# Causal attention in a pre-norm layer: probabilities transposed by DMAs of the SP queue instead of TensorE

## The edit

The transposes on TensorE, their PSUM bank and the copies on VectorE are gone. In their place the SP queue issues one transposing DMA for each query tile, from `pbuf` straight into `pt_hi` or `pt_lo`, once VectorE has scaled the tile and the earlier product with V has read the target. The exponential of slot k, which writes `pbuf[k % 2]`, waits until the DMAs of slot k - 2 have landed, and the product with V waits for the DMAs of its slots. On TensorE a slot's fills now follow its scores directly. The SP queue also loads the residual rows: four of these loads stand together ahead of the DMAs of slot 68, the others come after the last slot.

```diff
--- before.py
+++ after.py
@@ -38,19 +38,9 @@
     return 256 * (j + 1)
 
 
-def t_parts(k):
-
-    first, *rest = QT[k % 5]
-    n = 2 * first + 2
-    parts = [[(first, 0, 0, min(8, n))]]
-    if n > 8:
-        parts.append([(first, 0, 8, n - 8)] + [(j, width(first), 0, 2 * j + 2) for j in rest])
-    return parts
-
-
-
-PB = [sum(len(t_parts(i)) for i in range(k)) for k in range(NSLOT + 1)]
-CB = [sum(len(p) for i in range(k) for p in t_parts(i)) for k in range(NSLOT + 1)]
+def moved(k):
+
+    return sum(len(QT[i % 5]) for i in range(k % 2, k + 1, 2))
 
 
 
@@ -163,7 +153,8 @@
         ln_tr, ln_ev = sem("ln_transposed"), sem("ln_evacuated")
         pj_mm, pj_ev = sem("proj_mm"), sem("proj_ev")
         s_mm, s_mx, s_ex, s_rc, s_sc = (sem(n) for n in ("s_mm", "s_max", "s_exp", "s_rcp", "s_scaled"))
-        p_tr, p_ev = sem("p_transposed"), sem("p_evacuated")
+
+        pt_mv = [sem(f"p_moved{i}") for i in range(2)]
         av_mm, av_ev = sem("av_mm"), sem("av_ev")
         bo_ad, o_mm, o_ev = sem("bo_added"), sem("o_mm"), sem("o_ev")
         gu_cv = sem("gu_converted")
@@ -234,6 +225,24 @@
             return sm(10 + 4 * (k % 2) + i)
 
 
+        def load_res(s, tt):
+            s.dma_start(out=xa[:, tt * 2048:(tt + 1) * 2048],
+                        in_=x_in.ap()[tt * 256:tt * 256 + 128, :]).then_inc(rl[tt], 16)
+
+        def move_p(s, k):
+
+            h, c0 = k // 5, 0
+            for i, j in enumerate(QT[k % 5]):
+                s.wait_ge(s_sc, TB[k] + i + 1)
+                n = 2 * j + 2
+                src, j0 = (pt_hi, 4) if j >= 4 else (pt_lo, 0)
+                if h:
+
+                    s.wait_ge(av_mm, 2 * h - 1 if j >= 4 else 2 * h)
+                dst = src[:, 0:n * 512].rearrange("p (a b) -> p a b", a=n, b=512)[:, :, (j - j0) * 128:(j - j0 + 1) * 128]
+                s.dma_start_transpose(out=dst, in_=pbuf[k % 2][:, c0:c0 + width(j)]).then_inc(pt_mv[k % 2], 16)
+                c0 += width(j)
+
         def sp_program(s):
             s.dma_start(out=IDT.ap(), in_=id_in.ap()).then_inc(c_id, 16)
             for i in range(NT):
@@ -248,16 +257,18 @@
                     s.dma_start(out=MSK.ap(), in_=mask_in.ap()).then_inc(c_msk, 16)
                     s.dma_start(out=SGP.ap(), in_=sg_in.ap()).then_inc(c_sg, 16)
                     s.dma_start(out=SUP.ap(), in_=su_in.ap()).then_inc(c_su, 16)
-            for tt in range(NO):
-
-                if tt < 2:
+            for k in range(NSLOT):
+                if k == 68:
+
                     s.wait_ge(pj_mm, PJ[("v", 3, 15)] + 1)
-                elif tt < 4:
                     s.wait_ge(av_mm, 2 * 12)
-                else:
-                    s.wait_ge(av_mm, 2 * H)
-                s.dma_start(out=xa[:, tt * 2048:(tt + 1) * 2048],
-                            in_=x_in.ap()[tt * 256:tt * 256 + 128, :]).then_inc(rl[tt], 16)
+                    for tt in range(4):
+                        load_res(s, tt)
+                move_p(s, k)
+
+            s.wait_ge(av_mm, 2 * H)
+            for tt in range(4, NO):
+                load_res(s, tt)
             for n in range(32):
                 dm, tt = n // 8, n % 8
                 s.wait_ge(d_ev, 96 + n + 1)
@@ -381,24 +392,6 @@
                 v.tensor_scalar_mul(p, p, row_rcp(k, i)).then_inc(s_sc, 1)
                 c0 += width(j)
 
-        def dve_copy_p(v, k, part):
-            h = k // 5
-            v.wait_ge(p_tr, PB[k] + part + 1)
-            col = 0
-            for j, _, kt0, n in t_parts(k)[part]:
-                src = bank16(4)[:, col * 128:(col + n) * 128].rearrange("p (a b) -> p a b", a=n, b=128)
-                if j >= 4:
-
-                    if h:
-                        v.wait_ge(av_mm, 2 * h - 1)
-                    dst = pt_hi[:, kt0 * 512:(kt0 + n) * 512].rearrange("p (a b) -> p a b", a=n, b=512)[:, :, (j - 4) * 128:(j - 3) * 128]
-                else:
-                    if h:
-                        v.wait_ge(av_mm, 2 * h)
-                    dst = pt_lo[:, kt0 * 512:(kt0 + n) * 512].rearrange("p (a b) -> p a b", a=n, b=512)[:, :, j * 128:(j + 1) * 128]
-                v.tensor_copy(dst, src).then_inc(p_ev, 1)
-                col += n
-
         def dve_o(v, dm, tt):
             n = dm * 8 + tt
             v.wait_ge(o_mm, n + 1)
@@ -466,15 +459,9 @@
                     v.tensor_scalar_mul(BQS.ap(), BQS.ap(), SCL).then_inc(bqk_set, 1)
                     v.wait_ge(c_bk, 16)
                     v.tensor_scalar_mul(BKS.ap(), BKS.ap(), SCL).then_inc(bqk_set, 1)
-            for k in range(NSLOT + 1):
-                if k < NSLOT:
-                    dve_max(v, k)
-                if k:
-                    dve_copy_p(v, k - 1, 0)
-                if k < NSLOT:
-                    dve_scale(v, k)
-                if k and len(t_parts(k - 1)) > 1:
-                    dve_copy_p(v, k - 1, 1)
+            for k in range(NSLOT):
+                dve_max(v, k)
+                dve_scale(v, k)
             for dm in range(4):
                 for tt in range(NO):
                     dve_o(v, dm, tt)
@@ -530,6 +517,9 @@
 
         def act_exp(a, k):
             a.wait_ge(s_mx, TB[k + 1])
+            if k >= 2:
+
+                a.wait_ge(pt_mv[k % 2], 16 * moved(k - 2))
             c0 = 0
             for i, j in enumerate(QT[k % 5]):
                 a.activation(pbuf[k % 2][:, c0:c0 + width(j)], psf[:, c0:c0 + width(j)], AF.Exp,
@@ -640,23 +630,11 @@
                 c0 = c1
             m.then_inc(s_mm, 1)
 
-        def pe_tr(t, k, part):
-
-            t.wait_ge(s_sc, TB[k] + 1 if part == 0 else TB[k + 1])
-            done = CB[k] + sum(len(p) for p in t_parts(k)[:part])
-            if done:
-                t.wait_ge(p_ev, done)
-            col = 0
-            for j, c0, kt0, n in t_parts(k)[part]:
-                for kt in range(kt0, kt0 + n):
-                    m = t.transpose(bank16(4)[:, col * 128:(col + 1) * 128],
-                                    pbuf[k % 2][:, c0 + kt * 128:c0 + (kt + 1) * 128], IDT.ap())
-                    col += 1
-            m.then_inc(p_tr, 1)
-
         def pe_av(t, h, lo):
 
-            t.wait_ge(p_ev, CB[5 * h + 4 + lo])
+            k = 5 * h + 3 + lo
+            t.wait_ge(pt_mv[(k - 1) % 2], 16 * moved(k - 1))
+            t.wait_ge(pt_mv[k % 2], 16 * moved(k))
             if lo == 0:
                 t.wait_ge(pj_ev, PJ[("v", h // 4, 15)] + 1)
             if h or lo:
@@ -730,22 +708,14 @@
             for k in range(NSLOT + 1):
                 if k < NSLOT:
                     pe_s(t, k)
-                fill = fill_b(k) if k < NSLOT else []
-                if fill:
-                    pe_proj(t, fill[0])
-                if k:
-                    pe_tr(t, k - 1, 0)
-                if len(fill) > 1:
-                    pe_proj(t, fill[1])
-                if k and len(t_parts(k - 1)) > 1:
-                    pe_tr(t, k - 1, 1)
+                    for f in fill_b(k):
+                        pe_proj(t, f)
                 if k >= 5 and k % 5 < 2:
                     pe_av(t, k // 5 - 1, k % 5)
             pe_av(t, H - 1, 1)
             t.wait_ge(av_ev, 2 * H)
             t.wait_ge(s_ex, TB[NSLOT])
             t.wait_ge(pj_ev, NPJ)
-            t.wait_ge(p_ev, CB[NSLOT])
             for dm in range(4):
                 for tt in range(NO):
                     pe_o(t, dm, tt)
```

## The computation

```python
def _L0_attn_ref(X, Wq, bq, Wk, bk, Wv, bv, Wo, bo):
    B, S, D = X.shape                 # 4, 2048, 2048
    H = 16                            # heads of 128
    scale = 1.0 / np.sqrt(np.sqrt(128))
    Q = (X @ Wq.T + bq).reshape(B, S, H, d_head) * scale
    K = (X @ Wk.T + bk).reshape(B, S, H, d_head) * scale
    V = (X @ Wv.T + bv).reshape(B, S, H, d_head)
    scores = jnp.einsum('bqhd,bkhd->bhqk', Q, K)
    scores = jnp.where(causal[None, None], scores, -jnp.inf)
    attn = jax.nn.softmax(scores.astype(jnp.float32), axis=-1).astype(X.dtype)
    out = jnp.einsum('bhqk,bkhd->bqhd', attn, V).reshape(B, S, D)
    return out @ Wo.T + bo

x = x + _L0_attn_ref(_layernorm(x), Wq, bq, Wk, bk, Wv, bv, Wo, bo)
x = x + _L0_ffn_ref(_layernorm(x), ...)   # down(silu(gate(x)) * up(x)), 8-bit weights as int32
```

## Where the time went without the edit

| | |
|---|---|
| time, median of 3 runs | 1934.54 us |
| the profiled execution's own time | 1934.55 us |
| its span (slowest core; cores 1927.1 to 1933.0) | 1933.0 us |
| busy: TensorE / VectorE / ScalarE | 1813.5 us (94%) / 759.4 us (39%) / 398.2 us (21%) |
| transposes of probabilities, TensorE (L652) | 1152, 91.0 us busy |
| their copies, VectorE (L399) | 192, 102.6 us busy |
| chain that ended last, share of L652 / L399 | 3% / 1% |
| DMA queue of SP (q1) | 33.73 MB, 4.9% of 16 engines |
| layer norm ends, attention begins / ends | about 195 us / about 890 us |

### Profiler output for the unedited kernel

The page is one execution under the profiler, slowest core; times in us unless marked ns, Lnnn a source line. Parts: engine busy times, 40 slices in busy tenths (PEclk is TensorE's granted clock), DMA queues, the critical chain, the costliest instruction groups (busy, mean ns, idle before and its releaser), DMA issues.

```text
span 1933.0 us, 24262 instructions; the slowest of 8 cores (1927.1 to 1933.0 us)
## 1 busy us (share of the span) xinstructions
PE 1813.5 (94%) x9483; PEld 887.8 (46%) x9664; DVE 759.4 (39%) x1071; ACT 398.2 (21%) x612; POOL 89.8 (5%) x114
## 2 busy tenths in 40 slices
PE   0997999999999999858999999999999999999999
PEld 0543555555555554433454444444444444444444
DVE  2823444444444444573463421233224331233323
ACT  1533333333333333421031100000000100000000
POOL 0000000000000000033000000000000000000000
PEclk9998999999999999978999999999999999999999
DMA  8614111311131113177533342254325534135313
GB/s 193 219 32 71 23 22 23 66 23 23 23 66 23 22 31 102 22 112 173 107 71 72 66 88 44 55 98 87 67 55 105 95 74 80 36 63 107 65 55 121
DMA packets 23871, 139.11 MB, mean 72 GB/s; under 512 B 3408, under 2 KB 3536, under 8 KB 11984
## 3 DMA queue, kind: packets, MB, share of 16 engines
q0 software_dynamic: 14688, 103.82, 30.2%
q1 hardware_dynamic: 9072, 33.73, 4.9%
HBM read 232.95 MB, written 8.39 MB: 125 GB/s over the span
## 4 chain that ended last, share of the span: by engine, by line
PE 92%; DMA 3%; DVE 2%; issue 2%; ACT 0%; SPq 0%; DVEq 0%; ACTq 0%; POOLq 0%
PE PS L704 31%; PE PS L620 29%; PE PS L718 16%; PE PS L683 6%; PE PS L652 3%; PE PS L669 3%; PE PS L637 3%; DMA R<-x 2%; PE PS L586 1%; DMA R<-wkp 1%; PE PS L639 1%; DVE R L399 1%; DVE SM L369 0%; ACT R L535 0%; DVE BNS L349 0%
## 5 line engine op out<-in xcount | busy, mean ns | idle before, releaser
L704 PE MATMUL PS<-R 128*128 128x512 bf16 x2759 | 606.6, 379 | 4.8 <-DVE R L441 1.7
L620 PE MATMUL PS<-R 128*128 128x512 bf16 x2537 | 578.4, 381 | 13.2 <-DMA R<-wkp 11.7
L704 PEld LDWEIGHTS PS<-R 128*128 128x128 bf16 x2816 | 275.6, 98 | 335.1 <-issue 4.4
L620 PEld LDWEIGHTS PS<-R 128*128 128x128 bf16 x2560 | 248.2, 98 | 289.5 <-issue 17.0
L718 PE MATMUL PS<-R 128*128 128x512 bf16 x1380 | 303.1, 379 | 2.8 <-DVE R L441 1.4
L369 DVE TENSOR_REDUCE SM<-PS 128x1 f32<-128x2048 f32 (+7 forms) x128 | 169.2, 1353 | 150.9 <-PE PS L639 148.8
L577 ACT ACTIVATE R<-PS,SGP 128x512 f32<-128x512 f32 x88 | 60.5, 687 | 766.5 <-PE PS L704 766.5
L718 PEld LDWEIGHTS PS<-R 128*128 128x128 bf16 x1408 | 137.7, 98 | 167.7 <-issue 1.8
L535 ACT ACTIVATE R<-PS,SM 128x2048 bf16<-128x2048 f32 (+7 forms) x128 | 155.4, 1218 | 246.8 <-DVE SM L369 246.8
L399 DVE COPY R<-PS 128x1024 bf16<-128x1024 bf16 (+1 forms) x192 | 102.6, 555 | 232.2 <-PE PS L652 232.0
L451 DVE TENSOR_TENSOR R<-R,PS 128x512 f32<-128x512 f32 x128 | 88.1, 688 | 254.8 <-PE PS L718 254.8
(11 more groups left out here) (42 smaller groups left out, 619.0 us busy)
## 6 DMA issues: line engine op xcount, KB each, us to landing
R<-x SPq DMA_DIRECT2D x24, 1024.0 KB, 6.7
R<-wgp POOLq DMA_DIRECT2D x22, 1024.0 KB, 7.5
R<-wup POOLq DMA_DIRECT2D x22, 1024.0 KB, 7.5
R<-wdp POOLq DMA_DIRECT2D x8, 1536.0 KB, 12.1
R<-wdp POOLq DMA_DIRECT2D x8, 1280.0 KB, 9.4
R<-wvp POOLq DMA_DIRECT2D x4, 2048.0 KB, 16.1
R<-wkp POOLq DMA_DIRECT2D x16, 512.0 KB, 5.0
R<-wqp POOLq DMA_DIRECT2D x16, 512.0 KB, 5.1
```

The source lines that it names most:

```text
L620: m = t.matmul(bank(6 + n % 2), lhs, rhs, start=(c == 0), stop=(c == NCH - 1))
L704: m = t.matmul(bank(2 * up + half), w[:, w0:w0 + 128], h2F[:, c * 1024 + half * 512:c * 1024 + (half + 1) * 512], start=(c == 0), stop=(c ...
```

## A guess before measuring

TensorE was taken to bound the attention stage. Transposes gone (60 us) plus copy waits gone (12) less 14 given back made 58 us off, forecasting 1877 us, with a range of 1858 to 2000 us.

## Measured

New time over old: 0.9949, so faster.

| | before | after |
|---|---|---|
| undisturbed executions | 1934.07 to 1934.89 us | 1922.79 and 1926.4 us |
| ratio after / before | | 0.9949 (95% interval 0.9925 to 0.9973) |
| profiled execution's own time / its span | 1934.55 / 1933.0 us | 1926.4 / 1924.9 us |

The change thus gains about 0.5%, some 10 us, where 58 were forecast.

The account below looks back on a forecast made before the run.

Parts of the forecast that it names:

- the one on latency: Attention stage: each transposing DMA has about a slot of slack before the exponential two slots later, so latency should be hidden.
- The one term for that head: End of head 15, with no fills: the landing of the last DMA is exposed, giving back about 4 us.
- The removal of the transposes: Heads with fills: 0.44 us for each of nine groups, 4.0 us off each of 15 heads, about 60 us.
- The DMAs do keep up: Attention stage: 2304 KB a head takes 15 of 43 us at plain-load rate, so transposing may cost almost three times more.
- the four residual loads ahead of slot 68: Shared queue: four 1024 KB loads delay the transposes, some 27 us less the slack, giving back about 10 us.
- heads 12 to 14: There the second group of four slots also loses its 1.01 us wait for VectorE's copy, about 12 us off.
- the chain of maximum and exponential: Attention stage: scores, maximum and exponential take some 4.1 us plus scores and hand-overs, under the slot's 8.6 us.
- The rival: Attention stage: transposing DMAs four times a plain load, head 60 us instead of 47.2, end about 2140 us; slower 0.27.

## Looking back

### Why the prediction was wrong

**The main cause.** The change made the attention stage use the DMA engines, and in the last head their other user starved it. The loads of the output weights start when the last projection is done, at 785 us, and last until about 853 us. From 816 to 836 us each of the two queues got 275 packets; the transposing DMA moved 0.07 MB in that time and the loads 3.24 MB. One transposing DMA took 52.0 us to land, where half of all land within 4.0 us, the exponential that needed its buffer waited 43.4 us, and the last head took 88.9 us in place of 48.7. These 40 us are most of the lead of 49.8 us that the changed kernel had at the head's second slot. With the loads issued only after the last transpose, no transpose of that head took more than 4.3 us and the kernel took 1900.2 us, a ratio of 0.9822 to the kernel before in place of 0.9949, although the output projection then waited 15 us for its weights.

The Trainium skill, page "DMA: Bandwidth & Descriptors", section "Queues, rings and completion order", says that each DMA engine goes round its queues and switches at packets. The trace agrees (275 to 275, and 871 to 870 with smaller loads). Taking turns does not explain why the engines stood idle for half of the time from 796 to 806 us, so how much of the 40 us is owed to turns alone is open; that the loads cause the loss is shown by holding them back.

**The step that failed** is the one on latency: "each has about a slot of slack before the exponential two slots later needs its buffer, so latency should be hidden". The landing was priced from a load that has the engines to itself, 6.7 us for 1024 KB, and competition was priced only for loads of the same queue. The loads of GpSimd's queue were put at nothing, though the trace of the kernel before had four of 2048 KB that took 17.4 to 61.0 us from issue to landing, right through the last head:

```profile
834.24 1.06 POOL L317 DMA_DIRECT2D R<-wop  x2 [37.56 <-PE PS L620]
...
DMA to landing us min/median/max: 17.4/39.5/61.0
```

That was free as long as nothing else in that head needed a DMA. In the changed kernel it cost 40 us, a loss that no term of the sum held. The one term for that head, 4 us for the last landing with nothing left to hide it, came out (TensorE waits 3.43 us there).

**What was right.** The removal of the transposes is worth what was read from the distance between group starts: 0.44 us a group, 4.0 us a head, measured as 47.2 us against 43.2, and a lead of 49.7 us at head 12. Adding up the busy time of the removed transposes (91.0 us) would have overstated it. The DMAs do keep up with 43 us a head. And the four residual loads ahead of slot 68 cost about what was said: 10 us were forecast, and with them spread over four slots the kernel gained 8 (ratio 0.9909 in place of 0.9949). That is in part luck: the 10 us were 27 us of loads less a slack that was not worked out, and the last of the four loads landed 18.2 us after its issue.

**What was too large.** For heads 12 to 14 the sum had 8 us each, 4 for the transposes and 4 for waits on VectorE's copies. Head 12 gained 3.4 (38.1 to 34.7 us from its slot 1 to that of head 13), head 14 gained 2.9 (32.8 to 29.9), and in head 13 the residual loads hide what was gained. With one projection a slot instead of two, the scores now wait for the exponential of the slot before. Three of TensorE's waits in head 12 of the changed kernel:

```profile
695.37 0.70 PE L627 MATMUL PS<-R 128*128 128x512 bf16 x3 [1.60 <-ACT R L525]
...
701.67 0.59 PE L627 MATMUL PS<-R 128*128 128x512 bf16 x2 [1.60 <-ACT R L525]
...
706.75 1.02 PE L627 MATMUL PS<-R 128*128 128x512 bf16 x4 [0.93 <-ACT R L513]
```

A slot lasts 6.3 us here (695.37 to 701.67). The prediction had compared the chain of maximum and exponential with the 8.6 us of a slot with two projections, and took the price of the shorter slots from the old waits alone.

**The rival.** The way to the other side that was named, transposing DMAs four times as dear as plain loads, did not come about: their median landing is 4.0 us. What came is harm of the same kind in one head, by competition and not by price.

### What to carry to other kernels

When work moves from an engine to a DMA queue, list what the other queues carry in each stretch, not only what the moved work costs on an idle engine: loads that were free to be slow become the competitor. Here the packets of two queues took turns, and small ones lost against large ones by the ratio of their sizes (0.07 MB against 3.24 at 275 packets each). So try to start a bulk load behind the last latency-bound DMA, and weigh the wait that this leaves at its own consumer (15 us here for 40); cutting the load into pieces helped less (1915.0 us against 1900.2). And read the price of a removed group from the starts of its neighbours, but check each stage for the chain that takes over there.

### What the runs showed of the hardware

Transposing DMAs alone are fast, though their packets are about 0.25 KB. Queue 1 of the changed kernel from 858 to 872 us, with nothing else in flight:

```profile
q1 hardware_dynamic: 4285, 1.06, 39.3%
R<-R SPq DMA_TRANSPOSE x5, 3.1
```

That is 1.06 MB in 39.3% of 14 us, 193 GB/s while busy, and a median landing of 3.1 us. It is no ceiling: from 855 to 858 us, when what had piled up behind the loads was moved in one go, the trace shows up to 294 GB/s. The Trainium skill, page "Advanced Engine Details and Errata", section "X-Bar Transpose (TRN2)", expects 350 to 400 GB/s per core; the measurements lie below, at about half for single DMAs of these sizes, and they decide.

In both kernels a scaling on VectorE (128x2048, bf16) beside four bias additions on GpSimd took 11.91 us (before) and 12.81 us (after), and ended within 0.6 us of the end of the additions; the one of 1792 columns took 0.69 us after them. With the loads in pieces the additions began only after the scaling, and it took 0.76 us. With the loads held back, scalings beside the additions took 1.87 and 3.78 us. This points to the additions as what holds the scaling up, but no run changed them alone, and what sets the length is open.
